# Recurrent and patch products in f16 thirds, routing by eight tokens on logits, second norm on ScalarE, setup in another order

## The edit

Eleven instead of eight patch chunks are computed as three f16 products, and so is the recurrent product: VectorE writes h rounded to f16, h in f32, and, after the remainder of the patch split, the rest of h in f16. The second norm is applied by ScalarE, with a bias that VectorE computes from mean and inverse deviation ahead of the cell state. Routing finds the two largest logits of eight tokens (four, three and two at the end); the softmax is taken once at the end of the kernel. The rows wait in 18 buffers instead of 8, and are sent by a precomputed list of slots. The weights are loaded and split in another order, and the first slots no longer wait for all constants. The raw weights share memory with the upper half of the experts' low halves. The diff, cut:

```diff
-KS = 8
+KS = 11
...
-U = 8
-UG = 4
-GROUPS = 1 + (T - 1) // UG
-UB = 8
+UG = 8
+SIZES = [8] * 5 + [4] * 5 + [3, 2]
...
 NX = 4
 NPOS = 4
 NY = 8
-PACK, SEND = 5, 10
+NP = 18
+PACK = 4
...
+        late = ex_lo[:, E // 2:E, :, :].rearrange("p e m f -> p (e m f)").bitcast(F32)
+        ws_raw = late[:, 0:KS * HID].rearrange("p (a b) -> p a b", a=KS)
+        wih = late[:, KS * HID:(KS + 4) * HID].rearrange("p (a b) -> p a b", a=4)
+        whh = late[:, (KS + 4) * HID:(KS + 8) * HID].rearrange("p (a b) -> p a b", a=4)
...
-        def group_at(n):
-
-
-            if n == 3:
-                return 0, 0, 1
-            if n % UG == 3 and n >= 7:
-                return n // UG, n - (UG + 2), UG
+        def place(t):
+
+            g = max(i for i in range(GROUPS) if STARTS[i] <= t)
+            return g, t - STARTS[g]
+
+        def group_starting(n):
+
+            for g in range(GROUPS):
+                if STARTS[g + 1] - 1 + 3 == n:
+                    return g, STARTS[g], SIZES[g]
             return None
 
-        def place(t):
-
-            if t == 0:
-                return 0, 0
-            return (t - 1) // UG + 1, (t - 1) % UG
-
-
+        def quick(g):
+
+            return SIZES[g] < UG
+
+        def ready(g):
+
+            return STARTS[g + 1] - 1 + 3 + (1 if quick(g) else 3)
+
+        def send_slots():
+
+            slots, n, room = {}, 0, 0
+            for t in range(T):
+                first = ready(place(t)[0]) + 1
+                if first > n:
+                    n, room = first, 1
+                if room == 0:
+                    n, room = n + 1, (2 if n % 2 else 1) if t >= STARTS[4] else 1
+                slots.setdefault(n, []).append(t)
+                room -= 1
+            return slots
 
...
-            act.dma_start(ws[:, 0:KC, :], w).then_inc(w_in, 16)
-            act.dma_start(ws[0:KBIAS + 1, KC, :], w_rest).then_inc(w_in, 16)
+            act.dma_start(ws[:, 0:KC - KS, :], w[:, KS:KC, :]).then_inc(w_in, 16)
+            act.dma_start(ws[0:KBIAS + 1, KC - KS, :], w_rest).then_inc(w_in, 16)
+            act.dma_start(ws_raw, w[:, 0:KS, :]).then_inc(ws_in, 16)
 
             act.wait_ge(setup_dve, 1)
             act.activation(tc[:, 0:1], c2[:, 0:1], ACT.Tanh)
             act.wait_ge(w_in, 32)
 
-            act.activation(ws[:, KS:KC, :], ws[:, KS:KC, :], ACT.Copy, scale=W_SCALE)
-            act.activation(ws[0:KBIAS + 1, KC, :], ws[0:KBIAS + 1, KC, :], ACT.Copy,
+            act.activation(ws[:, 0:KC - KS, :], ws[:, 0:KC - KS, :], ACT.Copy, scale=W_SCALE)
+            act.activation(ws[0:KBIAS + 1, KC - KS, :], ws[0:KBIAS + 1, KC - KS, :], ACT.Copy,
                            scale=W_SCALE).then_inc(setup_act, 1)
-            act.activation(whi[:, :, :], ws[:, 0:KS, :], ACT.Copy, scale=W_SCALE).then_inc(setup_act, 1)
-            act.wait_ge(const_in, 16 * N_CONST)
-
-            act.activation(whh[:, :, :], whh[:, :, :], ACT.Copy, scale=0.5 * G_SCALE)
-            act.activation(wih_hi[:, :, :], wih[:, :, :], ACT.Copy, scale=G_SCALE)
-            act.activation(ident16[:, :], cst[:, C_ID:C_TRI], ACT.Copy)
-            act.activation(tri16[:, :], cst[:, C_TRI:C_ONE], ACT.Copy)
-            act.activation(ones16[:, :], cst[:, C_ONE:C_IOTA], ACT.Copy).then_inc(setup_act, 1)
-            act.wait_ge(setup_dve, 4)
+            act.wait_ge(ws_in, 16)
+            act.activation(whi[:, :, :], ws_raw, ACT.Copy, scale=W_SCALE).then_inc(setup_act, 1)
+
+            def split(t, a, b):
+
+                q, r = (t - 1) % NX, (t - 1) % 2
+                return act.activation(xhi[r][:, a:b, :], xraw[q][:, a:b, :], ACT.Copy)
+
+            def recurrent_weights():
+
+                act.wait_ge(first_in, 16 * N_FIRST)
+                act.activation(wih_hi[:, :, :], wih, ACT.Copy, scale=G_SCALE)
+                act.activation(whh_hi[:, :, :], whh, ACT.Copy, scale=0.5 * G_SCALE)
+                act.activation(ident16[:, :], cst[:, C_ID:C_TRI], ACT.Copy)
+                act.activation(tri16[:, :], cst[:, C_TRI:C_ONE], ACT.Copy)
+                act.activation(ones16[:, :], cst[:, C_ONE:C_IOTA], ACT.Copy).then_inc(setup_act, 1)
...
-                split = 1 <= t <= T - 1
-                if split:
-
-                    q, r = (t - 1) % NX, (t - 1) % 2
+                halved = 1 <= t <= T - 1
+                if halved:
                     patches_in(act, t)
                     if t > 2:
                         act.wait_ge(tok_done, (t - 2))
-                    act.activation(xhi[r][:, 0:KS // 2, :], xraw[q][:, 0:KS // 2, :], ACT.Copy)
+                    split(t, 0, KS // 2)
                 if 0 <= n <= T - 1:
                     through(act, c_done, n)
                     act.activation(tc[:, :], c2[:, :], ACT.Tanh, scale=0.5).then_inc(tc_done, 1)
-                at = group_at(n)
-                if at:
-                    g, t0, m = at
-                    act.wait_ge(r_dve, g * R + R_EXP)
-                    act.activation(pr[:, 0:m, :], lg[:, 0:m, :], ACT.Exp).then_inc(r_exp, 1)
-                if split:
-                    act.activation(xhi[r][:, KS // 2:KS, :], xraw[q][:, KS // 2:KS, :], ACT.Copy).then_inc(hi_done, 1)
+                if halved:
+                    split(t, KS // 2, KS).then_inc(hi_done, 1)
+                if n == -3:
+                    recurrent_weights()
+                t = n - 1
+                if 0 <= t <= T - 1:
+
+                    through(act, shift_done, t)
+                    if t >= NY:
+                        through(act, pay_lo, t - NY)
+                        through(act, yT_ps, t - NY)
+                    act.activation(yn[:, t % NY, :], h1[:, t, :], ACT.Identity, bias=shift2[:, t % 2:t % 2 + 1],
+                                   scale=rstd[:, 1:2]).then_inc(yn_done, 1)
...
+            act.wait_ge(under, 2)
+            act.activation(lg[:, :, :], lg[:, :, :], ACT.Exp)
+            act.activation(top[:, 1, :], top[:, 1, :], ACT.Exp).then_inc(exp_done, 1)
...
+                if both:
+                    dve.wait_ge(rstd_done, normed(n))
+                if post:
+                    dve.scalar_tensor_tensor(shift2[:, t1 % 2:t1 % 2 + 1], mv[:, 1, 0:1], -1.0, rstd[:, 1:2], ALU.mult,
+                                             ALU.mult).then_inc(shift_done, 1)
+                if 0 <= n <= T - 1:
                     through(dve, cb_done, n)
                     through(dve, ca_done, n)
                     dve.scalar_tensor_tensor(c2[:, :], ca[:, :], 0.5, cb[:, :], ALU.mult, ALU.add).then_inc(c_done, 1)
-                for k, route in enumerate((route_largest, route_first, route_second)):
-                    if group_at(n - k):
-                        route(*group_at(n - k))
-                if both:
-                    dve.wait_ge(rstd_done, normed(n))
+                if at:
+                    route_first(*at)
+                    if quick(at[0]):
+                        route_second(*at)
+                before = group_starting(n - 1)
+                if before and not quick(before[0]):
+                    route_second(*before)
                 if pre:
                     if t0 >= 2:
                         through(dve, xT_ps, t0 - 2)
-                    scaled(t0, 0, src0, xn[:, t0 % 2, :], xn_done)
-                if post:
-                    if t1 >= NY:
-                        through(dve, pay_lo, t1 - NY)
-                        through(dve, yT_ps, t1 - NY)
-                    scaled(t1, 1, src1, yn[:, t1 % NY, :], yn_done)
+                    dve.tensor_scalar(xn[:, t0 % 2, :], src0, mv[:, 0, 0:1], rstd[:, 0:1], ALU.subtract,
+                                      ALU.mult).then_inc(xn_done, 1)
                 if 0 <= n <= T - 1:
 
                     through(dve, tc_done, n)
+                    dve.scalar_tensor_tensor(h2_hi[:, n % 2, :], gate[:, 3, :], 1.0, tc[:, :], ALU.add,
+                                             ALU.mult).then_inc(h_hi_done, 1)
                     dve.scalar_tensor_tensor(h2[:, n % 2, :], gate[:, 3, :], 1.0, tc[:, :], ALU.add,
                                              ALU.mult).then_inc(h_done, 1)
                 t = n + 4
...
                     dve.wait_ge(hi_done, t)
                     dve.tensor_tensor(xlo[r][:, :, :], xraw[q][:, 0:KS, :], xhi[r][:, :, :],
                                       ALU.subtract).then_inc(lo_done, 1)
-                for k, route in enumerate((route_softmax, route_first_mask, route_second_mask, route_slots)):
-                    if group_at(n - k):
-                        route(*group_at(n - k))
+                if 0 <= n <= T - 1:
+                    through(dve, h_hi_done, n)
+                    through(dve, h_done, n)
+                    dve.tensor_tensor(h2_lo[:, n % 2, :], h2[:, n % 2, :], h2_hi[:, n % 2, :],
+                                      ALU.subtract).then_inc(h_lo_done, 1)
...
+                if n == -3:
+                    constants_in()
+                for g in range(GROUPS):
```

(172 more changed lines are left out.)

191 lines of the change are left out of this document (93 added, 98 removed).

## What the kernel has to compute

```python
tokens = concat(cls, patches @ W.T + b) * pos_embed          # (128, 65, 128)
h = tokens
x = layernorm(h)                                             # mean, variance, no affine
for t in range(65):                                          # LSTM
    i, f, g, o = split(x[:, t] @ W_ih.T + b_ih + b_hh + hid @ W_hh.T, 4)
    c = sigmoid(f) * c + sigmoid(i) * tanh(g)
    hid = sigmoid(o) * tanh(c)
    out[:, t] = hid
h = h + out
xt = layernorm(h).reshape(-1, 128)
probs = softmax(xt @ router_w.T + router_b)                  # 16 experts
topk_p, topk_i = top_k(probs, 2)
# each expert: gelu(xt @ w1.T + b1) @ w2.T + b2, weighted by its gate
h = h + sum over the two experts of gate * expert(xt)
```

## The kernel as it stood

| | before |
|---|---|
| median of three runs | 768.82 us (766.89 to 770.01) |
| the profiled execution's own time | 768.29 us |
| its span in the profile | 766.5 us |
| mean granted TensorE clock | 0.927 of full |
| TensorE busy | 642.7 us (84%) |
| VectorE busy | 591.8 us (77%) |
| ScalarE busy | 458.4 us (60%) |
| GpSimd busy | 451.1 us (59%) |

### One profiled run, no edit

The page is one execution under the profiler, slowest core; times in us unless marked ns, Lnnn a source line. Parts: engine busy times, 40 slices in busy tenths (PEclk is TensorE's granted clock), DMA queues, the critical chain, the costliest instruction groups (busy, mean ns, idle before and its releaser), DMA issues. The chain is left out here.

```text
span 766.5 us, 25416 instructions
## 1 busy us (share of the span) xinstructions
PE 642.7 (84%) x7853; PEld 612.8 (80%) x7853; DVE 591.8 (77%) x1976; ACT 458.4 (60%) x1285; POOL 451.1 (59%) x573
## 2 busy tenths in 40 slices
PE   2999999999999999999999410999999999999400
PEld 2999999999999999999899400899999999999300
DVE  2589889998898889888988660677777777777398
ACT  3356556656565656566555410788888888888300
POOL 0022386677777766777677764366666666666500
PEclk9799999999999999999999755899999999999755
DMA  8776677777777777777781025344334434343196
GB/s 306 238 259 229 222 243 241 241 243 244 242 242 246 244 241 239 246 246 239 239 255 55 28 77 129 85 118 113 113 104 115 110 111 112 106 118 83 53 367 256
DMA packets 72047, 141.67 MB, mean 185 GB/s; under 512 B 13222, under 2 KB 55666, under 8 KB 63598
## 3 DMA queue, kind: packets, MB, share of 16 engines
q1 hardware_dynamic: 61120, 120.43, 50.1%
q0 software_dynamic: 9280, 17.21, 6.6%
q10 hardware_dynamic: 1518, 2.41, 1.2%
HBM read 116.29 MB, written 25.66 MB: 185 GB/s over the span
## 5 line engine op out<-in xcount | busy, mean ns | idle before, releaser
L924 POOL DMA_INDIRECT back<-patches x160 | 156.7, 979 | 93.8 <-DVE patches L837 67.5
L944 PE MATMUL bank<-ws,patches 128*128 128x128 f32 (+1 forms) x1408 | 174.6, 281 | 9.8 <-DMA patches<-in_x 9.8
L905 POOL DMA_INDIRECT sent<-pay,slot_own x130 | 158.7, 1221 | 34.7 <-issue 34.7
L944 PEld LDWEIGHTS bank<-ws,patches 128*128 128x128 f32 (+1 forms) x1408 | 165.3, 195 | 9.7 <-issue 9.7
L495 ACT ACTIVATE bank<-bank,b1s 128x256 f32<-128x256 f32 x320 | 130.9, 454 | 61.6 <-PE bank L1053 61.6
L809 DVE TENSOR_TENSOR patches<-bank,patches 128x512 f16<-128x512 f32 x160 | 109.7, 686 | 56.3 <-ACT patches L504 36.8
L881 POOL TENSOR_TENSOR rstd<-veps,cst 128x2 f32<-128x2 f32 (+1 forms) x68 | 49.2, 724 | 116.9 <-DVE veps L596 115.5
L1053 PE MATMUL bank<-patches,ex_hi 128*128 128x256 f16 x640 | 112.2, 277 | 0.5 <-DVE patches L809 0.2
L1068 PE MATMUL bank<-ex_hi,patches 128*128 x1280 | 111.3, 219 | 0.7 <-DVE patches L809 0.7
L504 ACT ACTIVATE patches<-bank 128x512 f16<-128x512 f32 x160 | 97.6, 611 | 0.0
L944 PE MATMUL bank<-whi,xhi 128*128 128x128 f16 x512 | 90.2, 221 | 5.3 <-DVE xlo L631 5.3
(11 more groups left out here) (127 smaller groups left out, 1433.3 us busy)
## 6 DMA issues: line engine op xcount, KB each, us to landing
patches<-in_x SPq DMA_DIRECT2D x64, 1152.0 KB
patches<-sent SPq DMA_DIRECT2D x80, 130.0 KB
patches<-back SPq DMA_DIRECT2D x13, 640.0 KB, 5.8
ex_raw<-in_we SPq DMA_DIRECT2D x64, 128.0 KB
b2r<-in_b SPq DMA_DIRECT2D x80, 64.0 KB
posr<-in_pos SPq DMA_DIRECT2D x65, 64.0 KB
out_tower<-h SPq DMA_DIRECT2D x13, 320.0 KB, 4.3
back<-patches POOLq DMA_INDIRECT x160
```

Source lines behind the costliest of these rows:

```text
L905: pool.indirect_dma_start(sent, bass.IndirectOffsetOnAxis(ap=slot_own[:, g % 2, k, col:col + 1], axis=0), pay[:, t % NY, :], None, bounds_ ...
L924: pool.indirect_dma_start(back, bass.IndirectOffsetOnAxis(ap=dsti[n % NO][:, k:k + 1], axis=0), yo[n % NO][:, k, :], None, bounds_check=2 ...
L944: last = pe.matmul(bank_of, l, w_, start=(c == KS and k == 0), stop=(c == KS - 1 and k == 2))
```

## Forecast, written ahead of the run

The prediction took the tower's slot loop to bound the kernel, through VectorE's order and TensorE's wait for h's low half. 6.9 us a slot gives +34 us over 65 slots, less perhaps 10: about 792, predicted 790 us, range 758 to 810.

## Timing with the edit

The edit cost 6.5% of the run time.

| | before | after |
|---|---|---|
| median | 770.14 us (8 runs) | 819.49 us (8 runs) |
| ratio | | 1.065, 95% interval 1.0633 to 1.0667 |
| span of the profiled execution | 766.5 us | 817.2 us |
| TensorE / VectorE busy | 642.7 / 591.8 us | 635.4 / 628.0 us |

The change made the kernel 49 us slower. To see where, take the start of ScalarE's tanh of the cell state, once a slot, from the two timelines: 65 starts, 64 slot lengths.

A forecast was written before the change was run, and what follows sets the result against it.

The forecast's parts named there:

- slower, since VectorE's loop outgrows TensorE's: Tower slots: TensorE gets lighter while VectorE, in order and nearly full, gets more; slower was given chance 0.76.
- its forecast saving: TensorE, patch chunks: three f16 products take 0.17 us, an f32 chunk about 0.23; three chunks move, 0.18 us saved.
- decisive: Tower order: next slot's products and transpose wait for h's low half behind the remainder; about 0.7 us to the residual sum.
- the remainder grows by 0.4 us: VectorE, patch split: the remainder grows from 1024 to 1408 columns, from 1.21 to about 1.65 us.
- the cell state now waits behind the shift: VectorE: the cell state, which ran beside the 2.2 us from residual sum to end of GpSimd's power, waits behind the shift.
- shift, cell, tanh and high half take about 1.1 us: Tower loop, after GpSimd's power ends: these four operations together take about 1.1 us.
- VectorE's busy time a slot stays near 5.8 us: VectorE in the tower: larger remainder and added operations against one normalization less and routing 0.7 us a token cheaper; near 5.8 us.
- the loop is 6.4 us without routing and 6.9 with it: Tower slot length: 6.4 us, plus 0.5 for routing, gives 6.9; over 65 slots +34 us.
- the stretch from the residual sum to the end of the power: Tower loop: from VectorE's residual sum to the end of GpSimd's power, put at 2.2 us.
- The routing's share: Tower loop: routing adds 0.5 us a slot to the 6.4 us without it.
- setup and a shorter drain give back perhaps 10: Outside the tower: setup and a shorter drain return perhaps 10 us; the second stage is unchanged.

## Afterwards

### Why the prediction had the direction and missed the size

The change made the kernel slower, 819.49 against 770.14 us, because in the first stage (65 slots, one for each token; the tower) VectorE's program, which runs in order, became the longer one, and the work taken off TensorE is given back as idle time. Shown by: with two parts alone put back (eight instead of eleven f16 chunks, and the cell state computed ahead of the wait for GpSimd's power) the kernel took 780.13 us, and its first 46 slots 291.4 us, against 289.6 before and 322.6 with the change. That VectorE's order, rather than another engine's, is what these two parts lengthen is read from its timeline: from 100 to 400 us it was busy 268.8 us in 47 slots before and 256.4 us in 41 after. By these numbers its own work went from 5.7 to 6.2 us a slot (an estimate, as are the next two), and its waits for other engines from 0.4 to 0.9 us, 0.5 of that for GpSimd's power. So about half of the longer slot is work and half is waiting.

- Forecast: slower, since VectorE's loop outgrows TensorE's. This was right. TensorE's busy share of 100 to 200 us fell from 95.9 to 84.0%, and its forecast saving came, 0.17 us for three f16 products against 0.23 for an f32 chunk.
- Forecast: decisive is that the low half of h (what f16 rounding leaves of h) is computed behind the remainder of the patch split, so that the loop closes through TensorE, whose next products wait for that half. This step failed. With the low half moved ahead of the remainder the kernel took 808.31 us, 11 of 49 us back. VectorE hardly waits for TensorE: from 100 to 400 us it waited 6.2 us for the transpose of h, 0.15 us a slot, and each slot's residual sum stands behind the previous slot's remainder in VectorE's own program, whoever waits for the low half. One thing that run leaves: TensorE then waited 33.4 us in 100 to 400 us, instead of 38.4, for another product that stands behind the remainder, so no run took TensorE out from behind it altogether.
- Forecast: the remainder grows by 0.4 us. This was right in size (1.214 to 1.623 us), and worth full price. With eight chunks alone the kernel took 792.92 us: 26.6 us, which is 0.41 times 65. That run shortens ScalarE's split too, and the slots did not all lose the same, so the exact match is in part luck.
- Forecast: the cell state now waits behind the shift (the bias of the second norm) and so behind GpSimd's power. This was right, and worth 20.5 us by itself (798.95 us with the cell state ahead).
- Forecast: shift, cell, tanh and high half take about 1.1 us. This is the term of the sum that was mis-sized: in the slot from 302 to 309 us they took 1.85 us, from the end of the power to the end of the high half, for the shift was put at a small operation's price. On VectorE the shift took 0.62 us and the cell 0.54 on average. GpSimd goes on to a 0.66 us operation as soon as its power is done, which is the very moment that VectorE is released, and the shift ends with it. Of 520 shifts in the changed kernel and seven variants of it, the 447 beside that operation took 0.61 us or more, the 18 beside one of some 0.45 us took 0.38 or 0.39, and the 39 that met nothing on GpSimd 0.14 or 0.15. The Trainium skill's page "SBUF — State Buffer", section "Who interferes with whom", says that a VectorE instruction with two SBUF inputs contends with a GpSimd instruction that reads SBUF, and that the order of issue decides which of the two blocks the other. The trace agrees by these durations; no run took GpSimd's operation away, and what that would bring to the whole was not measured.
- Forecast: VectorE's busy time a slot stays near 5.8 us. It came to 6.2 by the estimate above. The shift beside GpSimd's operation instead of alone (0.62 against 0.14 us) and the longer cell state (0.54 against 0.35) are together more than the difference.
- Forecast: the loop is 6.4 us without routing and 6.9 with it, against 6.38. Measured were 6.66, 7.20 and, over the whole tower, 6.27. These differences make the tower 60 us longer instead of 34, and that is the miss of the range. That 6.4 came so near 6.66 is luck: beside the 0.75 us that were missing, the other terms of the loop were put 0.5 us too long together, above all the stretch from the residual sum to the end of the power, 1.9 us and not 2.2. The routing's share, put at 0.5 us a token, was right on average; by the slot lengths a group of eight adds some 3.8 us, 0.5 a token, and a group of four, where one token is sent a slot, 3.9 to 4.4, about 1.0.
- The last 18 slots, 27 us of the 60, were not looked at apart. Their routing in fours costs about 7 us (with routing by eight up to token 55 they lost 7.4) and the two sends in a slot about 3 (lost with one send a slot). At the 0.72 us a slot of the rest of the tower they would have lost 13 anyway. This leaves some 4 us without an owner; the granted clock, 0.91 of full there against 0.98 before, may have a part in it, and was not tested.
- Forecast: setup and a shorter drain give back perhaps 10. This was right, 3.0 and 6.4 us. Both ways of making the late slots shorter lost it: they took 3 and 7 us off the last slots and added 19 us behind the tower, where the second stage waits for the last rows to arrive. From the last send to the end it is 293 to 295 us in the kernel before, the changed one and both of these.

Left open: what the f16 recurrent product costs by itself (two operations of 0.29 us on VectorE against 0.5 us on TensorE) was not tried alone, and neither was the second norm back on VectorE. Nor do the gains add: with the low half and the cell state both moved ahead the kernel took 803.58 us, more than with the cell state alone. There TensorE waited 31 us of 100 to 400 us for a product behind the remainder, so with the cell state ahead the path through TensorE is not ruled out.

### What to carry to other kernels

When two engines are both some 90% busy, work that leaves one and lands on the other is priced at the receiver, here at nearly its full length; a saving on the other was worth nothing here past the point where it had idle time. For an engine that runs in order, write out one period of its program with its waits, in the trace's own durations, before asking through which other engine the loop closes: its own list is a loop already. And an operation that waits for another engine's result started here, nearly every time, just when that engine started its next one; look up what that is before pricing it.

### What the runs showed of the hardware

- An operation of one value per partition took 0.61 us or more on VectorE beside a GpSimd operation of 0.66 us, in some slots up to 0.82 (447 of 447 times), 0.38 or 0.39 beside one of some 0.45 (18 times), and 0.14 or 0.15 where it met none (39 times).
- Three f16 products of 128 x 128 x 128 start within 0.17 us, where an f32 one takes 0.23, at the full granted clock (1.00 from 300 to 307.5 us before the change): a gain on TensorE of 0.06 us a chunk, against 0.14 us a chunk on VectorE for the remainder (0.41 us for three).
- On GpSimd, an indirect DMA directly behind the small copy that it needs started 0.86 us after that copy; before the change, with a 0.7 us operation between the two, the gap ahead of the DMA was 0.17 us.
